# A linear attention and a top-2 expert layer on one core: how TensorE's sequencer reads the expert offsets, and three waits per tile

## The chip, the cores and the metric

The kernel runs on one core of one Trainium2 chip. The metric is device time in microseconds (us) of one execution; several executions are timed and their median is given.

## What is computed

The reference is a transformer-like block on two sequences of 4096 rows of 256 numbers, in float32:

```python
x = layernorm(x + attn(x))          # linear attention: q, k through relu + 1e-6
x = layernorm(x + ffn(x))

def ffn(x):                         # x: 2 sequences x 4096 rows x 256
    logits = x @ router_w.T         # 8 experts
    top_vals, top_idx = top_k(logits, 2)
    top_w = softmax(top_vals)
    y = square(relu(x @ w1[e])) @ w2[e]        # e: 256 -> 512 -> 256
    return sum over the two chosen e of top_w * y
```

Each of the 8192 rows goes through the two experts that its router chose, so there are 16384 pairs of a row and an expert.

## The kernel before

The attention comes first, one sequence after the other. Then the rows are sorted by expert: each sequence gets 71 tiles of 128 slots in DRAM (`x_slots`), where a tile holds rows of one expert only. GpSimd scatters the rows of x to their slots (L438). NS = 142 tiles in all then run through the expert pipeline, which is the part that the change touches.

A tile takes four stages on TensorE, and step s of the pipeline runs stage one of tile s, stage two of tile s-1, stage three of tile s-2 and stage four of tile s-3, in this order:

- `slots_transpose` (matmuls at L675): 4 transposes of the tile's rows, into PSUM. VectorE copies them out (L1363) and counts `t_ev`.
- `first_product` (L687): 6 matmuls of 512 columns with the expert's W1. ScalarE applies relu (L853) and counts `z_ev`.
- `relu_transpose` (L698): 4 float32 transposes. ScalarE squares them (L859) and counts `sq_ev`; VectorE splits the square in two halves (L1387, L1389) and counts `h_ev`.
- `second_product` (L708): 12 matmuls of 256 columns with W2. ScalarE scales by the gate into one of four buffers YS (L874) and counts `y_ev`; GpSimd scatters the buffer to `y_rows` in DRAM (L452). ScalarE writes a buffer again only when the scatter of four tiles before has landed.

All PSUM and SBUF buffers between the stages are double, by the tile's parity. The engines' instructions stand in one stream each, and waits on semaphores are instructions of the stream or ride on one.

Which expert a tile belongs to is known only at run time. VectorE writes EID, one int32 word per tile with the offset of its expert's weights in W1 and W2 (L1277). TensorE's sequencer reads words of EID into registers (`weights_of`, L714 to L718; its instruction is TENSOR_LOAD at L716) and works out the address of each weight operand from them. One such instruction stands at the start of each pass of eight steps. There are 18: three passes are written out (PEEL = 24 steps), a loop makes 14 more (L743), and one is written out for the end. The first reads 7 words from word 0, the loop's read 10 words from word 8i-3, as do the second and the third, and the last reads 9 words from word 133.

Two other things run beside the pipeline. In the first part GpSimd still scatters the rows of the second sequence, two rows' tiles (L438) for each result or two (L452). From step 80 on, VectorE, ScalarE and GpSimd also finish the rows of the first sequence, one block of 128 rows for two steps (`sum_rows` and `sum_scale` in VectorE's stream, `out_sqrt` and `out_apply` in ScalarE's). After the last tile the second sequence's rows are finished (L763 to L765, L918).

Of the kernel before, what the change touches and what calls it, by code (L numbers as in the profile page):

```python
# [5 lines left out]
def linear_attention_then_top2_experts(nc, x_in, w_qkv, w_out, b_out, router_w, w1_in, w2_in, out):  # L6
# [21 lines left out]
    f32, f32r, f16, bf16, i32 = mybir.dt.float32, mybir.dt.float32r, mybir.dt.float16, mybir.dt.bfloat16, mybir.dt.int32  # L28
# [5 lines left out]
    P = 128  # L34
    B, T, D = x_in.shape
    E, _, H = w1_in.shape
    DC, HC = D // P, H // P
    NT = T // P
# [3 lines left out]
    NS = B * ST  # L42
# [18 lines left out]
    with ctx:  # L61
        def sb(name, shape, dt):
            return ctx.enter_context(nc.sbuf_tensor(name, shape, dt))

        def sem(name):
            return ctx.enter_context(nc.semaphore(name))
# [82 lines left out]
        PIDX = sb("PIDX", [P, B, E], i32)  # L149
        SE = sb("SE", [P, E], f32)  # L150
        EIDF = sb("EIDF", [P, NS], f32)
        EID = sb("EID", [P, NS], i32)
        REV = sb("REV", [P, E], f32)
        TOK = sb("TOK", [P, B * NT], f32)
        JROW = sb("JROW", [P, ST], f32)
# [7 lines left out]
        def region(words):  # L163
# [51 lines left out]
        t_mm, t_ev, z_mm, z_ev, rt_mm, sq_ev, h_cp, h_ev, y_mm, y_ev, meta, meta_step = (sem(n) for n in (  # L215
            "t_mm", "t_ev", "z_mm", "z_ev", "rt_mm", "sq_ev", "h_cp", "h_ev", "y_mm", "y_ev", "meta", "meta_step"))
# [274 lines left out]
        def _(pe):  # L491
# [157 lines left out]
            def count_slots(b):  # L649

                pe.wait_ge(mask_rdy, b + 1)
                nc.tensor.matmul(PS[:, 0, COUNTS], UPPER[:], MK[:, :, :].rearrange("p e t -> p (e t)"), start=True, stop=True)
                nc.tensor.matmul(PS[:, 1, COUNTS], ONESB[:], MK[:, :, :].rearrange("p e t -> p (e t)"),
                                 start=True, stop=True).then_inc(cnt_mm, 1)
# [12 lines left out]
            def slots_transpose(j, v, first=False):  # L667
                if v % 2 == 0:

                    pe.wait_ge(s_g[v // 2], 16 * (j // 8 + 1) if isinstance(j, int) else (j - v) * 2 + 16)  # L670
                if not first:
                    pe.wait_ge(t_ev, j - 1)
                for c in range(DC):
                    for s in range(2):
                        last = nc.tensor.transpose(PS16[:, v % 2, (2 * c + s) * P:(2 * c + s + 1) * P],  # L675
                                                   XGH[:, v, s * D + c * P:s * D + (c + 1) * P], ID16[:])
                last.then_inc(t_mm, 1)

            def first_product(j, v, w, first=False):

                pe.wait_ge(t_ev, j + 1)
                if not first:
                    pe.wait_ge(z_ev, j - 1)
                n = 0
                for c in range(DC):
                    for xp, wp in THREE:
                        last = nc.tensor.matmul(PS[:, 2 + v % 2, :], XTF[:, v % 2, (2 * c + xp) * P:(2 * c + xp + 1) * P],  # L687
                                                W1f[:, ds(w + (2 * c + wp) * H, H)],
                                                start=(n == 0), stop=(n == 3 * DC - 1))
                        n += 1  # L690
                last.then_inc(z_mm, 1)

            def relu_transpose(j, v, first=False):
                pe.wait_ge(z_ev, j + 1)
                if not first:
                    pe.wait_ge(sq_ev, j - 1)
                for c in range(HC):
                    last = nc.tensor.transpose(PS[:, 4 + v % 2, c * P:(c + 1) * P], RL[:, v % 2, c * P:(c + 1) * P], ID[:])  # L698
                last.then_inc(rt_mm, 1)

            def second_product(j, v, w, first=False):
                pe.wait_ge(h_ev, j + 1)
                if not first:
                    pe.wait_ge(y_ev, j - 1)
                n = 0
                for c in range(HC):
                    for hp, wp in THREE:
                        last = nc.tensor.matmul(PS[:, 6 + v % 2, 0:D], HHL[:, v % 2, hp, c * P:(c + 1) * P],  # L708
                                                W2f[:, ds(w + (2 * c + wp) * D, D)],
                                                start=(n == 0), stop=(n == 3 * HC - 1))  # L710
                        n += 1
                last.then_inc(y_mm, 1)

            def weights_of(first, n):  # L714

                return nc.values_load_multi_w_load_instructions(  # L716
                    EID[0:1, ds(first, n)], engines=[mybir.EngineType.PE], min_val=0, max_val=(E - 1) * EW,
                    skip_runtime_bounds_check_because="route() counts from 1 to E experts at or before each tile")[1]  # L718

            def step(s, k, w1, w2):  # L720

                known = isinstance(s, int)
                if known and s == COUNT_STEP + 1:
                    pe.wait_ge(cnt_used, 2)
                if not known or s < NS:
                    slots_transpose(s, k, first=known and s < 2)
                if not known or 0 <= s - 1 < NS:
                    first_product(s - 1, (k - 1) % 8, w1, first=known and s - 1 < 2)
                if not known or 0 <= s - 2 < NS:
                    relu_transpose(s - 2, (k - 2) % 8, first=known and s - 2 < 2)  # L730
                if known and s == COUNT_STEP:
                    pe.wait_ge(t_ev, s + 1)
                    count_slots(1)
                if not known or 0 <= s - 3 < NS:
                    second_product(s - 3, (k - 3) % 8, w2, first=known and s - 3 < 2)

            for i in range(PEEL // 8):
                first = max(8 * i - 3, 0)
                w = weights_of(first, 8 * i + 7 - first)
                for s in range(8 * i, 8 * i + 8):  # L740
                    step(s, s % 8, w[max(s - 1, 0) - first], w[max(s - 3, 0) - first])
            ROUNDS = NS // 8
            with pe.Fori(PEEL // 8, ROUNDS) as i:  # L743
                w = weights_of(i * 8 - 3, 10)
                for k in range(8):
                    step(i * 8 + k, k, w[k + 2], w[k])
            first = ROUNDS * 8 - 3
            w = weights_of(first, NS - first)
            for s in range(ROUNDS * 8, NS + 3):
                step(s, s % 8, w[min(s - 1, NS - 1) - first], w[s - 3 - first])  # L750
# [177 lines left out]
        def _(dve):  # L928
# [247 lines left out]
            def then(ins):  # L1176

                ins.then_inc(r_step, 1)
                r_n[0] += 1
                dve.wait_ge(r_step, r_n[0])  # L1180
# [89 lines left out]
            def route_tables_b(b):  # L1270
# [5 lines left out]
                then(V.tensor_scalar(EIDF[:, own], EIDF[:, own], -1.0, None, ALU.add))  # L1276
                V.tensor_scalar(EID[:, own], EIDF[:, own], float(EW), None, ALU.mult).then_inc(eid_rdy, 1)  # L1277

# [245 lines left out]
```

## Time and profile before

| | us |
|---|---|
| median of 3 runs | 969.59 |
| their range | 965.73 to 971.68 |
| span of the profiled execution | 965.2 |
| TensorE busy with matmuls in it | 779.2 (81%) |
| VectorE busy | 616.6 (64%) |
| GpSimd busy | 441.7 (46%) |

The profile is one execution. Its span runs from the first to the last instruction. Times in rows count from the span's start. PE is TensorE's matmuls, PEld its weight loads, PEldq what its sequencer handles alone (waits, register work, the read of EID); DVE is VectorE, ACT ScalarE, POOL GpSimd. Work of PEldq is not counted as busy. The expert pipeline runs from 389 to about 902 us, the attention and the sorting before that, the last rows after it.

### The profile page before, as it was taken

To read this page: it belongs to the slowest core of one execution; us is meant where nothing else is said; L and a number is where in the kernel's file an instruction comes from. 1 tells how busy PE (TensorE), PEld (TensorE's weight loads), DVE (VectorE), ACT (ScalarE), POOL (GpSimd) and SP (SyncE) were. 2 spreads that over 40 slices of the span, in tenths; PEclk is the share of its full clock that TensorE was granted. 3 is DMA by queue.
4 is the path that set the end of the run, shared out by engine and by line. 5 is a ranking of instruction groups with operands and counts; after the bars stand their busy time and mean duration, and the time that the engine had idled before them with its cause. 6 is when DMAs were issued, how large, how long until landed. Compare 5 with 4: busy or idle time off the path is not lost.

```text
span 965.2 us, 18264 instructions
## 1 busy us (share of the span) xinstructions
PE 779.2 (81%) x5102; PEld 600.4 (62%) x5103; DVE 616.6 (64%) x2017; ACT 367.8 (38%) x698; POOL 441.7 (46%) x416
## 2 busy tenths in 40 slices
PE   6676655888869870889899999999999999999564
PEld 5565544676658750567667766666676666767343
DVE  4343334588896694776445444544888888988475
ACT  2322223143411064344334444444555554545224
POOL 0144232333217777124777776223555454545341
PEclk9877777899979995899999999999999999999877
DMA  9611210400002222322344443223343443432465
GB/s 283 202 44 44 77 54 1 122 0 1 1 1 100 105 95 77 95 69 90 125 133 146 134 134 122 70 67 109 120 128 115 131 127 110 135 117 86 150 204 194
DMA packets 78587, 99.35 MB, mean 103 GB/s; under 512 B 9019, under 2 KB 69069, under 8 KB 78544
## 3 DMA queue, kind: packets, MB, share of 16 engines
q1 hardware_dynamic: 64816, 63.91, 22.4%
q0 software_dynamic: 13728, 34.91, 9.7%
q8 instruction: 21, 0.34, 0.2%
q14 instruction: 22, 0.18, 0.1%
HBM read 53.65 MB, written 48.03 MB: 105 GB/s over the span
## 4 chain that ended last, share of the span: by engine, by line
PE 53%; issue 17%; POOL 13%; DVE 10%; ACT 3%; DMA 3%; SPq 0%; POOLq 0%; ACTq 0%; DVEq 0%
PE PS L687 19%; PE PS L708 19%; POOL x_slots L438 7%; PE PS L698 6%; PE PS L675 4%; POOL W L419 3%; PE PS L556 2%; POOL X L407 1%; PE PS L572 1%; DMA W<-y_rows 1%; PE PS L765 1%; DVE X L1088 1%; DMA BB<-in_L_attn_b_out_dram 1%; DVE XT L1013 1%; DVE VAR L1064 1%
## 5 line engine op out<-in xcount | busy, mean ns | idle before, releaser
L452 POOL DMA_INDIRECT y_rows<-Qb,YID x142 | 151.0, 1063 | 227.3 <-ACT Qb L874 215.1
L708 PE MATMUL PS<-W,Qb 128*128 x1704 | 211.4, 274 | 2.0 <-DVE Qb L1389 1.9
L687 PE MATMUL PS<-W,Qb 128*128 x852 | 211.5, 385 | 1.3 <-DVE Qb L1363 0.7
L708 PEld LDWEIGHTS PS<-W,Qb 128*128 128x128 f16 x1704 | 167.4, 99 | 22.1 <-issue 2.8
L438 POOL DMA_INDIRECT x_slots<-X,IDX x128 | 128.7, 1006 | 57.6 <-issue 38.7
L853 ACT ACTIVATE Qb<-PS 128x512 f32<-128x512 f32 x142 | 84.8, 597 | 170.3 <-PE PS L687 170.3
L1387 DVE CAST Qb<-Qb 128x512 f16<-128x512 f32 x142 | 64.4, 453 | 117.8 <-ACT Qb L859 117.5
L687 PEld LDWEIGHTS PS<-W,Qb 128*128 128x128 f16 x852 | 79.3, 99 | 70.6 <-issue 7.0
L572 PE MATMUL PS<-WKR,XT 128*128 128x264 f32 x384 | 72.9, 361 | 56.9 <-ACT XT L774 37.7
L874 ACT ACTIVATE Qb<-PS,GATE 128x256 f32<-128x256 f32 x142 | 67.2, 473 | 111.7 <-PE PS L708 95.6
L572 PEld LDWEIGHTS PS<-WKR,XT 128*128 128x128 f32 x384 | 67.5, 258 | 63.3 <-ACT XT L774 39.5
L675 PE MATMUL PS<-ID,Qb 128*128 128x128 f16 x568 | 55.5, 221 | 60.9 <-issue 30.5
L1389 DVE TENSOR_TENSOR Qb<-Qb 128x512 f16<-128x512 f32 x142 | 98.4, 693 | 4.9
L698 PEld LDWEIGHTS PS<-ID,Qb 128*128 128x128 f32 x568 | 72.2, 143 | 28.1 <-issue 1.4
L698 PE MATMUL PS<-ID,Qb 128*128 128x128 f32 x568 | 86.6, 276 | 0.0
L675 PEld LDWEIGHTS PS<-ID,Qb 128*128 128x128 f16 x568 | 42.6, 99 | 69.5 <-issue 35.7
L859 ACT ACTIVATE Qb<-PS 128x512 f32<-128x512 f32 x142 | 84.1, 592 | 0.8 <-PE PS L698 0.8
L1363 DVE COPY Qb<-PS 128x512 f16<-128x512 f16 x142 | 59.8, 421 | 34.5 <-PE PS L675 30.1
L600 PE MATMUL PS<-X,KS 128*128 128x258 f32 x256 | 58.8, 381 | 0.0
L600 PEld LDWEIGHTS PS<-X,KS 128*128 128x128 f32 x256 | 47.4, 190 | 6.3
L586 PE MATMUL PS<-XT,WQT 128*128 128x512 f32 x192 | 51.1, 414 | 0.0
L407 POOL TENSOR_TENSOR X<-X,BB 128x1024 f32<-128x1024 f32 x12 | 28.3, 2355 | 48.7 <-issue 48.7
(198 smaller groups left out, 1033.8 us busy)
## 6 DMA issues: line engine op xcount, KB each, us to landing
Qb<-x_slots SPq DMA_DIRECT2D x71, 260.0 KB, 2.9
X<-in_L_attn_x_dram SPq DMA_DIRECT2D x16, 512.0 KB, 7.0
KS<-y_rows SPq DMA_DIRECT2D x32, 256.0 KB, 2.8
W<-y_rows SPq DMA_DIRECT2D x16, 512.0 KB, 5.5
out_dram<-STG SPq DMA_DIRECT2D x32, 128.0 KB, 1.7
out_dram<-KS SPq DMA_DIRECT2D x8, 512.0 KB, 3.3
y_rows<-Qb,YID POOLq DMA_INDIRECT x142, 2.5
STG<-in_L_ffn_w_dram SPq DMA_DIRECT2D x8, 256.0 KB, 3.4
```

The costliest lines, as they stand in the source:

```text
L438: nc.gpsimd.indirect_dma_start(out=x_slots, out_offset=bass.IndirectOffsetOnAxis(ap=IDX[:, b, k, t:t + 1], axis=0), in_=X[:, t + b * NT, : ...
L452: nc.gpsimd.indirect_dma_start(out=y_rows, out_offset=bass.IndirectOffsetOnAxis(ap=YID[:, j % 8, :], axis=0), in_=YS[:, v, :], in_offset=N ...
L572: last = nc.tensor.matmul(PS[:, 2 + t % 2, 0:DR], XT[:, xp, c, t * P:(t + 1) * P], WKR[:, wp, c, :], start=(n == 0), stop=(n == 3 * DC - 1))
L600: last = nc.tensor.matmul(PS[:, 6 + m, 0:D + 2], KS[:, u, t, m * P:(m + 1) * P], X[:, gi * GT + t, 0:D + 2], start=(g == 0 and t == 0), st ...
L675: last = nc.tensor.transpose(PS16[:, v % 2, (2 * c + s) * P:(2 * c + s + 1) * P], XGH[:, v, s * D + c * P:s * D + (c + 1) * P], ID16[:])
L687: last = nc.tensor.matmul(PS[:, 2 + v % 2, :], XTF[:, v % 2, (2 * c + xp) * P:(2 * c + xp + 1) * P], W1f[:, ds(w + (2 * c + wp) * H, H)], ...
L698: last = nc.tensor.transpose(PS[:, 4 + v % 2, c * P:(c + 1) * P], RL[:, v % 2, c * P:(c + 1) * P], ID[:])
L708: last = nc.tensor.matmul(PS[:, 6 + v % 2, 0:D], HHL[:, v % 2, hp, c * P:(c + 1) * P], W2f[:, ds(w + (2 * c + wp) * D, D)], start=(n == 0) ...
L853: nc.scalar.activation(RL[:, v % 2, :], PS[:, 2 + v % 2, :], ACT.Relu, scale=R_SCALE).then_inc(z_ev, 1)
L859: nc.scalar.activation(H32[:, v % 2, :], PS[:, 4 + v % 2, :], ACT.Square).then_inc(sq_ev, 1)
L874: nc.scalar.activation(YS[:, v % 4, :], PS[:, 6 + v % 2, 0:D], ACT.Copy, scale=GATE[:, v:v + 1]).then_inc(y_ev, 1)
L1389: V.tensor_tensor(HHL[:, v % 2, 1, :], H32[:, v % 2, :], HHL[:, v % 2, 0, :], ALU.subtract).then_inc(h_ev, 1)
```

## The change

The words of EID are read twelve at a time from word 8i-4 in the loop and in the second and third pass, eight from word 0 in the first, and ten from word 132 in the last. Word 8i-4 lies at a multiple of 16 bytes; EID's row is made two words longer, to a multiple of 16 bytes. Which words a step uses does not change. Besides, three waits of TensorE's stream go: `t_ev` ahead of the transposes, `z_ev` ahead of the first product and `sq_ev` ahead of the relu's transposes. Each of them asks for the state of two tiles before, and a wait of another stage one step earlier in the same stream has asked for it, or for something that comes after it.

```diff
-        EID = sb("EID", [P, NS], i32)
+        EID = sb("EID", [P, 4 * (-(-NS // 4))], i32)
...
                     pe.wait_ge(s_g[v // 2], 16 * (j // 8 + 1) if isinstance(j, int) else (j - v) * 2 + 16)
-                if not first:
-                    pe.wait_ge(t_ev, j - 1)
...
                 pe.wait_ge(t_ev, j + 1)
-                if not first:
-                    pe.wait_ge(z_ev, j - 1)
...
                 pe.wait_ge(z_ev, j + 1)
-                if not first:
-                    pe.wait_ge(sq_ev, j - 1)
...
-                first = max(8 * i - 3, 0)
-                w = weights_of(first, 8 * i + 7 - first)
+                first = max(8 * i - 4, 0)
+                w = weights_of(first, 8 * i + 8 - first)
...
-                w = weights_of(i * 8 - 3, 10)
+                w = weights_of(i * 8 - 4, 12)
                 for k in range(8):
-                    step(i * 8 + k, k, w[k + 2], w[k])
-            first = ROUNDS * 8 - 3
+                    step(i * 8 + k, k, w[k + 3], w[k + 1])
+            first = ROUNDS * 8 - 4
```

## Rows read from the trace of the kernel before

**Rows 1.** The page's first part: span; busy us, share of the span, instructions.
```profile
span 965.2 us, 18264 instructions
PE 779.2 (81%) x5102; PEld 600.4 (62%) x5103; DVE 616.6 (64%) x2017; ACT 367.8 (38%) x698; POOL 441.7 (46%) x416
```

**Rows 2.** Table of waits: who waited for what: total us, times, longest.
```profile
PE PS L675 <- issue: 30.5, 17, 2.8
```

**Rows 3.** Chain of work, whole: start us, us, what; five of fifteen issue pieces.
```profile
469.28 2.82 issue
...
755.88 1.92 issue
784.53 2.02 issue
...
843.64 1.96 issue
874.01 1.66 issue
```

**Rows 4.** Line L716: count, min/median/max ns, starts; then five of the eighteen alone.
```profile
L716 PEldq TENSOR_LOAD <-EID x18: 1443/2502/2850, 368.5 to 873.0; - x18
...
L716 PEldq TENSOR_LOAD <-EID x1: 1443/1443/1443, 368.5 to 368.5; - x1
L716 PEldq TENSOR_LOAD <-EID x1: 2527/2527/2527, 409.9 to 409.9; - x1
L716 PEldq TENSOR_LOAD <-EID x1: 2794/2794/2794, 584.6 to 584.6; - x1
L716 PEldq TENSOR_LOAD <-EID x1: 2410/2410/2410, 755.1 to 755.1; - x1
L716 PEldq TENSOR_LOAD <-EID x1: 2501/2501/2501, 873.0 to 873.0; - x1
```

**Rows 5.** PE in order of time: start us, us, line, op: three tiles' transposes.
```profile
562.79 0.39 PE L675 MATMUL PS<-ID,Qb 128*128 128x128 f16 x4
566.05 0.39 PE L675 MATMUL PS<-ID,Qb 128*128 128x128 f16 x4
...
850.55 0.39 PE L675 MATMUL PS<-ID,Qb 128*128 128x128 f16 x4
```

**Rows 6.** Lines of waits on PEldq, and groups by line: busy, mean ns, idle before.
```profile
L672 PEldq ALU_OP  x14: 32/36/36, 472.0 to 845.5; - x14
...
L683 PEldq EVENT_SEMAPHORE  x126: 51/51/51, 393.7 to 894.3; - x126
...
L696 PEldq EVENT_SEMAPHORE  x140: 51/51/51, 398.6 to 897.6; - x140
...
L687 PE MATMUL PS<-W,Qb 128*128 x852 | 211.5, 385 | 1.3 <-DVE Qb L1363 0.7
L708 PE MATMUL PS<-W,Qb 128*128 x1704 | 211.4, 274 | 2.0 <-DVE Qb L1389 1.9
```

**Rows 7.** Stretches after two gaps: PE, PEld, DVE, ACT, POOL busy, granted clock, DMA.
```profile
786.00:791.00 5.00, 4.46 (x35) 3.25 (x36) 3.17 (x8) 1.99 (x4) 2.05 (x4) 1.00 0.22 73
846.00:851.00 5.00, 5.00 (x29) 3.52 (x28) 2.67 (x7) 1.36 (x3) 1.01 (x2) 0.66 0.08 32
```

**Rows 8.** Stretches with GpSimd full, columns as in rows 7.
```profile
469.00:498.00 29.00, 26.18 (x197) 18.71 (x195) 14.36 (x44) 12.40 (x25) 22.30 (x23) 0.94 0.43 138
...
556.00:584.00 28.00, 26.21 (x209) 19.54 (x208) 13.70 (x40) 12.47 (x24) 21.41 (x22) 1.00 0.42 136
```

**Rows 9.** ScalarE and GpSimd in order of time: one result written, and its scatter.
```profile
586.00 0.47 ACT L874 ACTIVATE Qb<-PS,GATE 128x256 f32<-128x256 f32 x1 [0.82 <-PE PS L708]
...
593.12 1.00 POOL L452 DMA_INDIRECT y_rows<-Qb,YID  x1 [0.30 <-issue]
```

**Rows 10.** VectorE in order of time: first and last of seven tiles' copies.
```profile
763.37 0.42 DVE L1363 COPY Qb<-PS 128x512 f16<-128x512 f16 x1
...
783.58 0.42 DVE L1363 COPY Qb<-PS 128x512 f16<-128x512 f16 x1
```

## The prediction

> **What bounds the kernel now.** I read the page first, for the span (965.2 us) and to see that TensorE is busy for 81% of it, more than any other engine [rows 1]. Then the table of waits, for what TensorE still waits for: 17 times it stands still ahead of a tile's transposes with "issue" as the reason, which means that no other engine kept it, 30.5 us in all [rows 2]. Then the chain of work, for whether these gaps lie on the path: fifteen of them do, from 469.28 to 874.01 us, and they sum to 28.5 us [rows 3]. The two that are missing are the gaps ahead of the second and third written-out pass; they have 30.5 - 28.5 = 2.0 us together.
>
> The line of the read of EID tells what fills a gap [rows 4]. The read that starts at 584.6 takes 2.79 us and ends at 587.39. TensorE has work in its queue until 585.81 (start of that gap in the chain, between those shown), 1.2 us past the start of the read, and goes on at 587.64, 0.25 us after its end. For the read at 755.1 the cover is 0.78 us, since the gap opens at 755.88 [rows 3, 4]. So the sequencer can't feed TensorE while it reads, and each 0.1 us off the read is 0.1 us off the gap until the gap is gone. Between gaps TensorE is the bound: tile follows tile every 3.26 us [rows 5], and its matmuls at L687 and L708 wait 1.3 and 2.0 us in the whole kernel [rows 6].
>
> **The read of EID.** 18 instructions before, 18 after. The first (1443 ns, at 368.5) is done before the first tile's rows are there, so it costs nothing either way. No row shows a read of twelve words, or an unbroken one from a 16-byte boundary with a whole number of 16-byte pieces; this is the unknown of the case, and I bound it. Cheapest: the first read took 7 words in 1443 ns, 206 ns a word, and if that is the price of fetching one 16-byte piece, three pieces take 0.62 us. Dearest: twelve words at the slowest loop read's price (2850 / 10 = 285 ns a word) take 3.4 us.
>
> Between them I ask which count explains the rows best. By words the prices are 206 ns (7 words), 241 to 285 (10 words in the loop) and 278 (9 words): nine words cost as much as ten (2501 against 2410 to 2527), so words alone don't set it. By pieces touched, whole or not: 722 ns for the first (2 pieces), 803 to 950 in the loop (3), 834 for the last (3). By reads, if a piece of which all four words are wanted comes in one and every loose word in one of its own: the first has 1 + 3 = 4 reads (361 ns), the loop 3 + 1 + 3 = 7 (344 to 407), the last 3 + 1 + 2 = 6 (417). The third fits first and loop best, though the last is off by a read. I take it: 0.36 us a read, so 3 x 0.36 = 1.08 us for twelve aligned words and 4 x 0.36 = 1.44 for the last's ten (two pieces, two loose words).
>
> - Two written-out passes: the read falls by about 1.4 us, the gap is 1.0, so all of it goes: 2.0 us.
> - Fourteen loop passes: their reads sum to 36.2 us (2.58 each; smallest, largest and two others in [rows 4]); 36.2 - 14 x 1.08 = 21.1 us. The gaps are longer than what falls (2.79 - 1.08 = 1.71 of 1.83; 2.41 - 1.08 = 1.33 of 1.92), so all of it counts.
> - The last: 2.50 - 1.44 = 1.06 of its 1.66.
>
> Together 24.2 us.
>
> The Trainium skill, page "Runtime: NRT & Kernel Launch", section "Instruction fetch mechanics", says that a register load costs about 200 ns for each register, even in bulk. The first read agrees (206); the loop's reads are dearer (241 to 285). By this rule twelve words take longer than ten, and the change loses; it is a rival below.
>
> **The three waits.** The order of work stays, as each wait is implied by another. What goes is 51 ns a piece on the sequencer (126 at L683, 140 at L696, and some of L672) [rows 6]. It is hidden by TensorE's queue, which inside a pass never runs dry for the sequencer: the whole idle time at L687 and L708 is 3.3 us and is put down to other engines. So nothing inside passes; at most 3.3 us, and no less than 0, as no wait is added. Only at the head of a loop pass does the sequencer stand on the path: there it works out a count for the `t_ev` wait (L672, 14 times, 36 ns [rows 6]) between the end of the read and the first matmul. That step goes with the wait: with its spacing under 0.1 us, 14 times, I take 1 us. The two more words of EID and two more registers cost nothing that a row shows: VectorE writes the same elements.
>
> **The clock.** After four of the fifteen gaps the granted clock falls: 0.66 in the stretch after the gap at 843.64, but 1.00 after the longer one at 784.53 [rows 7, 3]. In the first the tile takes 850.55 - 845.60 = 4.95 us instead of 3.26 [rows 3, 5], 1.69 more, its matmuls partly at 1.2 GHz instead of 2.4. Four times that is at most 6.8, for gaps of 1.96 us and more. After the change the longest gap is about 2.82 - 1.7 = 1.1 us and the common one 0.1 to 0.6. I take 5 of it (0 to 6.8).
>
> **What takes something back.** GpSimd is full from 469 to 584 us: 22.30 us busy and 23 pauses of 0.30 in 29 us, later 21.41 and 22 pauses in 28 [rows 8, 9]. Faster tiles don't make it faster. At its end a result that ScalarE has ready at 586.47 is scattered only at 593.12, 6.65 us late [rows 9]. Up to there the change brings tiles forward by about 4 x 1.5 + 2 x 1.7 = 9.4 us, which makes it 16; ScalarE has four buffers, 4 x 3.26 = 13 us. Some 3 us too much, of which TensorE's double buffers take a part: I count 2 us (0 to 3).
>
> VectorE in the output part: seven copies stand at 763.37 to 783.58 [rows 10], six tiles in 20.21 us with no idle time, so 3.37 us a tile and 26.95 us a pass. The pass now takes 784.53 - 755.88 = 28.65 [rows 3]. VectorE lets it fall by 1.70, and the read gives 1.33, so this cap just doesn't bite.
>
> Sum: 24.2 + 1 + 5 - 2 = 28.2 us. On the profiled execution that gives 965.2 - 28.2 = 937.0. Its span is 4.4 under the median of the runs (969.59), which holds what lies around a span and how runs differ; I take the gain off the median: 941.4.
>
> **Rivals.**
> - *The gain goes to another engine.* Where GpSimd or VectorE delays a stage, the sequencer reaches the read later and loses its cover (0.78 us at 755.1 against 1.2 at 584.6). For it: VectorE has only 0.37 us a pass to spare, and GpSimd is full. Against: ScalarE and TensorE are double buffered. If six late passes and four early ones lose 0.6 us each, 6 us go; about 948.
> - *The price goes by pieces touched.* Words 8i-3 to 8i+6 touch three pieces, words 8i-4 to 8i+7 three. At 722 ns, the first read's price, twelve words take 2.17: 0.4 less than now, 15 x 0.4 = 6 us; at the loop's own price nothing falls. 963 to 969, say 966. For it: nine words cost what ten do. The Trainium skill ("SBUF — State Buffer", "Specifications (TRN2)") gives SBUF lines of 16 bytes with a penalty for each new line; it leads to the same three before and three after. No row here shows whether a sequencer's read goes by them.
> - *The price goes by words: slower.* Each of 16 reads gains two words of 258 ns, 16 x 0.52 = 8.3 us, the last one word more. Gaps grow to about 2.4 us, and if the clock falls after four more of them, 6.8 more. 969.6 + 8.3 + 6.8 - 1 = 984. It decides from the point where a read of twelve takes more than 2.58 us; over 1% slower (9.7 us) needs 3.1, or fewer with the clock. For it: the first read's 206 ns a word. Against: nine words at the price of ten.
>
> **How the numbers follow.** My forecast 0.62, the gain taken by another engine 0.15, by pieces 0.13, by words 0.10. The forecast's own range is 932 (0.62 us a read, all four slow stretches gone, nothing lost to GpSimd) to 951 (1.6 us a read, two slow stretches left). The range for 8 in 10 takes in the first rival and the near end of the second: 930 to 964. A measurement of this kernel can tell about 1%, 9.7 us, from no change: faster by more than that are the first two, 0.77; within it 0.13; slower 0.10.
>
> **What would show it.** Right: L716's rows at 0.6 to 1.5 us; the "issue" gaps ahead of L675 at 3 to 12 us in all instead of 30.5; a clock of 1.00 in the stretches after them; loop passes of 26.3 us early and 27 late. Wrong: L716 at 2.2 us or more; or short reads with new idle time at L687 and L708 that names VectorE, or ScalarE waiting for the scatters' landing for more than its few times now. The forecast hangs on the price of an aligned read, which no row shows.

## The result, and the profile after

| | before | after |
|---|---|---|
| median of 4 runs, us | 968.85 | 938.52 |
| their range | 965.73 to 971.68 | 934.82 to 939.93 |
| span of the profiled execution | 965.2 | 937.9 |

The kernel before ran once more beside the changed one, so its median is of four runs now. The ratio is 0.969, with an interval of 0.966 to 0.973: 3.1% faster. The forecast was 941.4 us for the median and 937.0 for the profiled span. (Lines of code move up by two to six: L675 is now L673, L687 is L683, L698 is L692, L708 is L702, L716 is L710, L874 is L868.)

The page's first part, as in [rows 1]:

```profile
span 937.9 us, 17941 instructions
PE 769.8 (82%) x5102; PEld 592.7 (63%) x5103; DVE 614.0 (65%) x2017; ACT 365.9 (39%) x698; POOL 442.9 (47%) x416
```

The line of the read of EID, and its last read alone (count, min/median/max ns, starts), as in [rows 4]:

```profile
L710 PEldq TENSOR_LOAD <-EID x18: 775/917/1547, 366.7 to 848.8; - x18
...
L710 PEldq TENSOR_LOAD <-EID x1: 1547/1547/1547, 848.8 to 848.8; - x1
```

A typical read takes 0.92 us where it took 2.50, though it fetches two words more. The table of waits (total us, times, longest) shows where that went, and what came instead:

```profile
ACT Qb L868 <- DMA y_rows<-Qb,YID: 45.2, 21, 4.6
...
PE PS L673 <- issue: 7.1, 10, 1.5
...
PE PS L702 <- DVE Qb L1383: 4.0, 6, 1.3
```

The gaps of 30.5 us [rows 2] are down to 7.1, and none is longer than 1.5 us. But ScalarE now waits 45.2 us for scatters to land before it may write a result buffer again; before it was 9.6 us in 4 waits. And TensorE's second product waits 4.0 us for VectorE's split, where it waited 1.9 [rows 6]. To see where the time was won, take the start of a tile's transposes at four places, PE in order of time, of before and of after. The first row is that of the pipeline's start; the others are one tile past the head of the third pass, past the head of the pass in which the output work begins, and past the head of the last pass.

```profile
389.02 1.03 PE L675 MATMUL PS<-ID,Qb 128*128 128x128 f16 x8 [28.18 <-DMA Qb<-x_slots]
...
446.05 0.39 PE L675 MATMUL PS<-ID,Qb 128*128 128x128 f16 x4
...
674.57 0.39 PE L675 MATMUL PS<-ID,Qb 128*128 128x128 f16 x4
...
878.95 0.39 PE L675 MATMUL PS<-ID,Qb 128*128 128x128 f16 x4
```

```profile
389.52 1.03 PE L673 MATMUL PS<-ID,Qb 128*128 128x128 f16 x8 [30.30 <-DMA Qb<-x_slots]
...
443.71 0.39 PE L673 MATMUL PS<-ID,Qb 128*128 128x128 f16 x4
470.81 0.39 PE L673 MATMUL PS<-ID,Qb 128*128 128x128 f16 x4
...
501.59 0.39 PE L673 MATMUL PS<-ID,Qb 128*128 128x128 f16 x4
...
661.94 0.39 PE L673 MATMUL PS<-ID,Qb 128*128 128x128 f16 x4
...
853.65 0.39 PE L673 MATMUL PS<-ID,Qb 128*128 128x128 f16 x4
```

| stretch | before | after | less |
|---|---|---|---|
| start to third pass | 57.03 | 54.19 | 2.84 |
| eight passes ahead of the output work | 228.52 | 218.23 | 10.29 |
| seven passes beside the output work | 204.38 | 191.71 | 12.67 |

That is 25.8 us, nearly all of the 27.3 by which the span fell; the last four tiles take 13.06 us in both. GpSimd scatters rows of the second sequence until 591 us, so beside the first five of the eight middle passes. Two of these stand out: from 470.81 to 501.59 a pass takes 30.78 us, and three passes on, from 554.49 to 582.92, one takes 28.43; the others take 26.3 to 27.1.

### The profile page after: what moved, and what is told of

Read it like the earlier page. It is cut to its first block, busy times and chain, and to the rows that moved or that the text cites. A ratio compares the mean times of both kernels' runs of the same rounds, so it can differ in the third digit from the quotient of the medians.

```text
span 937.9 us, 17941 instructions
## 1 busy us (share of the span) xinstructions
PE 769.8 (82%) x5102; PEld 592.7 (63%) x5103; DVE 614.0 (65%) x2017; ACT 365.9 (39%) x698; POOL 442.9 (47%) x416
## 4 chain that ended last, share of the span: by engine, by line
PE 42%; POOL 20%; issue 17%; DVE 12%; DMA 4%; ACT 3%; SPq 0%; ACTq 0%; POOLq 0%; DVEq 0%
PE PS L683 15%; PE PS L702 15%; POOL x_slots L438 11%; PE PS L692 5%; PE PS L673 3%; POOL W L419 3%; POOL y_rows L452 2%; PE PS L556 2%; POOL X L407 2%; POOL x_slots L445 1%; DMA y_rows<-Qb,YID 1%; PE PS L572 1%; DMA W<-y_rows 1%; DVE X L1082 1%; DVE VAR L1058 1%
## 5 line engine op out<-in xcount | busy, mean ns | idle before, releaser
L702 PE MATMUL PS<-W,Qb 128*128 x1704 | 209.5, 273 | 4.1 <-DVE Qb L1383 4.0
L683 PE MATMUL PS<-W,Qb 128*128 x852 | 208.2, 381 | 1.1 <-DVE Qb L1357 0.7
L702 PEld LDWEIGHTS PS<-W,Qb 128*128 128x128 f16 x1704 | 165.5, 98 | 24.4 <-issue 5.8
L683 PEld LDWEIGHTS PS<-W,Qb 128*128 128x128 f16 x852 | 78.7, 98 | 70.3 <-issue 4.6
L868 ACT ACTIVATE Qb<-PS,GATE 128x256 f32<-128x256 f32 x142 | 67.3, 474 | 131.9 <-PE PS L702 82.5
L692 PEld LDWEIGHTS PS<-ID,Qb 128*128 128x128 f32 x568 | 70.9, 141 | 28.3 <-ACT Qb L847 1.3
L673 PE MATMUL PS<-ID,Qb 128*128 128x128 f16 x568 | 55.3, 221 | 38.7 <-DMA Qb<-x_slots 30.3
L692 PE MATMUL PS<-ID,Qb 128*128 128x128 f32 x568 | 85.3, 273 | 0.8 <-ACT Qb L847 0.8
L673 PEld LDWEIGHTS PS<-ID,Qb 128*128 128x128 f16 x568 | 42.5, 98 | 46.5 <-DMA Qb<-x_slots 30.7
L586 PE MATMUL PS<-XT,WQT 128*128 128x512 f32 x192 | 49.0, 401 | 0.0
```

Of the source, the lines that this page charges most:

```text
L868: nc.scalar.activation(YS[:, v % 4, :], PS[:, 6 + v % 2, 0:D], ACT.Copy, scale=GATE[:, v:v + 1]).then_inc(y_ev, 1)
```

## Experiments

Two theories stand against each other at the start. Mine: the price of a read goes by whole 16-byte pieces and loose words, so twelve words are cheap because they are three whole pieces. Its rivals: by words, or by pieces touched. After the result a second question came up: what keeps some passes at 27 us and more, if a tile takes TensorE 3.27 us (26.1 for eight)? Each ratio below is to runs of the kernel before that were made beside that experiment (their medians are 964.4 to 970.6 us), so kernels of different experiments are compared by their ratios and by stretches of their profiles.

**1. The read alone.** The changed kernel with the three waits put back.

```diff
+                if not first:
+                    pe.wait_ge(t_ev, j - 1)
...
+                if not first:
+                    pe.wait_ge(z_ev, j - 1)
...
+                if not first:
+                    pe.wait_ge(sq_ev, j - 1)
```

> The changed kernel with the three waits put back, so that only the read of EID differs from the kernel before. If the gain is the read's: the reads stay at 0.86 to 1.11 us, and the time is that of the changed kernel plus 0 to 3 us, 938 to 942. If the waits carry a good part of the gain: 950 or more.

Measured: 938.15 us, ratio to before 0.970 (0.965 to 0.976). Its waits and its reads:

```profile
PE PS L675 <- issue: 7.0, 11, 1.3
...
L716 PEldq TENSOR_LOAD <-EID x18: 779/936/1437, 364.8 to 847.3; - x18
```

The read alone gives the whole gain; gaps and reads are those of the changed kernel.

**2. The waits alone.** The kernel before without the three waits (the three removals of the diff, nothing else).

> The kernel before without the three waits, its reads unchanged (10 words from word 8i-3, 2.4 to 2.85 us). If the waits are hidden: 966 to 969, the gaps ahead of the transposes still about 30 us. If they matter: 950 to 960, with the gaps or the idle time inside the passes shorter.

Measured: 963.63 us against 964.40 of the kernel before beside it, ratio 0.998 (0.995 to 1.001). The row of its gaps:

```profile
PE PS L673 <- issue: 31.0, 17, 2.7
```

As long as before (30.5 [rows 2]). The times alone could not tell 1 us, since the interval reaches from 5 us less to 1 us more; but a wait at the head of a pass would lie in these gaps, and they are no shorter here, nor longer in experiment 1 (7.0 against 7.1). The waits cost nothing that can be measured, at the head of a pass either.

**3. Twelve words off the boundary.** The changed kernel, but the loop reads from word 8i-3.

```diff
-                w = weights_of(i * 8 - 4, 12)
+                w = weights_of(i * 8 - 3, 12)
...
-                    step(i * 8 + k, k, w[k + 3], w[k + 1])
+                    step(i * 8 + k, k, w[k + 2], w[k])
```

> The changed kernel, but the loop's passes read twelve words from word 8i-3. If the 16-byte boundary is what makes the read cheap: by words 12 x 0.258 = 3.1 us a read and 975 to 990 us in all; by whole pieces and loose words (3 + 1 + 1 pieces' reads, 6 of 0.36) 2.2 us and 955 to 965. If only the count (a multiple of four) matters: 0.9 us and 936 to 942.

Measured: 984.64 us in one run, beside 964.40. Its reads; then the stretch after its gap at 829.56 (us; PE, PEld, DVE, ACT, POOL busy; granted clock, DMA) and PE in order of time there:

```profile
L710 PEldq TENSOR_LOAD <-EID x18: 791/2934/3405, 363.6 to 890.3; - x18
...
832.00:837.00 5.00, 5.00 (x29) 3.27 (x30) 1.28 (x4) 1.20 (x2) 0.92 (x2) 0.66 0.06 26
...
831.93 0.47 PE L673 MATMUL PS<-ID,Qb 128*128 128x128 f16 x4 [2.37 <-issue]
...
836.88 0.39 PE L673 MATMUL PS<-ID,Qb 128*128 128x128 f16 x4
```

The same twelve words, one word further on, take 2.93 us: 0.24 each, like the ten of before (2.58 / 10 = 0.26). My count (two whole pieces and four loose words, 6 x 0.36 = 2.2 us) falls; off the boundary the price goes by words. The time is also the 984 of the rival "by words", but that is in part luck: this run lies 20.2 us above the kernel before beside it, where the rival had 14.4. Its longer gaps are there (1.96 to 3.07 us ahead of the fourteen loop passes), but after twelve of them a tile takes 4.87 us or more (here 836.88 - 831.93 = 4.95, at a lower granted clock), where the rival counted eight such tiles.

**4. The row's padding.** EID 142 words wide, as before, the reads as in the changed kernel.

```diff
-        EID = sb("EID", [P, 4 * (-(-NS // 4))], i32)
+        EID = sb("EID", [P, NS], i32)
```

> The changed kernel, but EID's row keeps 142 words, so it is no whole number of 16-byte pieces. If only where the read begins and how long it is count: reads of 0.86 to 1.11 us, 936 to 942 us in all. If the row's length counts too: reads of 2.4 us or more and 965 to 985.

Measured: 937.28 us in one run, reads of 782, 920 and 1576 ns (min, median, max). The padding does nothing: all reads are of partition 0, where the padding moves no word.

**5. The price by itself.** Ten more reads ahead of the first pass, while TensorE waits some 28 us for the first rows; the first steps take the same offsets from them. The forms in order of their lines, L731 to L740: 4, 8, 12, 16 words from word 0; 4, 8, 12 from word 1; 7, 10, 11 from word 0.

```diff
+            r4 = ...values_load...(EID[0:1, 0:4], ...)
...
+            u8 = ...values_load...(EID[0:1, 1:9], ...)
```

In a first kernel of this kind no step used the ten reads, and its trace has only the eighteen of L710; it is one more run of the changed kernel, at 937.88 us. What was expected of the ten reads there:

> The changed kernel with ten more reads of EID ahead of the first pass, whose values nothing uses: 4, 8, 12 and 16 words from word 0, 4, 8 and 12 words from word 1, and 7, 10 and 11 words from word 0. They run while TensorE waits 30 us for its first rows, so the time in all stays at 934 to 942 us. Whole pieces from a boundary: 0.68, 0.78, 0.86, 0.95 us (0.09 a piece). From word 1, if every word is fetched alone: 0.8 to 1.0, 1.7 to 2.0, 2.5 to 3.1. From word 0 with a rest: if only the rest is fetched word by word, 7 and 10 words 1.4 to 1.55 and 11 words more than 10 by a word's 0.2 to 0.25; if a rest makes all words single, 1.4 to 1.7 (7), 2.1 to 2.5 (10), 2.3 to 2.8 (11).

With the reads used, twice with the same kernel:

> The price table again, now with values that the first pass uses, so that the reads are in the program: 4, 8, 12 and 16 words from word 0, 4, 8 and 12 from word 1, 7, 10 and 11 from word 0. Whole pieces from a boundary: 0.68, 0.78, 0.86, 0.95 us (0.09 a piece). From word 1, every word fetched alone: 0.8 to 1.0, 1.7 to 2.0, 2.5 to 3.1. From word 0 with a rest: 7 and 10 words 1.4 to 1.55 if only the rest goes word by word, and 11 words a word's 0.2 to 0.25 more than 10; 1.4 to 1.7, 2.1 to 2.5 and 2.3 to 2.8 if a rest makes all words single. In all 934 to 942 us, as the reads fall into TensorE's 30 us wait for its first rows.

> The same kernel once more, for a second look at the same ten reads: whether a price repeats within 0.05 us. In all 934 to 942 us.

Measured, the lines of the reads in the first of the two runs, and last the line of the eighteen reads that the kernel has of its own:

```profile
L731 PEldq TENSOR_LOAD <-EID x1: 526/526/526, 367.9 to 367.9; - x1
L732 PEldq TENSOR_LOAD <-EID x1: 855/855/855, 368.4 to 368.4; - x1
L733 PEldq TENSOR_LOAD <-EID x1: 1018/1018/1018, 369.4 to 369.4; - x1
L734 PEldq TENSOR_LOAD <-EID x1: 1239/1239/1239, 370.4 to 370.4; - x1
L735 PEldq TENSOR_LOAD <-EID x1: 1012/1012/1012, 371.7 to 371.7; - x1
L736 PEldq TENSOR_LOAD <-EID x1: 2296/2296/2296, 372.8 to 372.8; - x1
L737 PEldq TENSOR_LOAD <-EID x1: 3319/3319/3319, 375.2 to 375.2; - x1
L738 PEldq TENSOR_LOAD <-EID x1: 1102/1102/1102, 378.5 to 378.5; - x1
L739 PEldq TENSOR_LOAD <-EID x1: 1120/1120/1120, 379.7 to 379.7; - x1
L740 PEldq TENSOR_LOAD <-EID x1: 1559/1559/1559, 380.9 to 380.9; - x1
...
L710 PEldq TENSOR_LOAD <-EID x18: 596/930/1532, 382.5 to 848.0; - x18
```

From a boundary 4, 8, 12, 16 words take 0.53, 0.86, 1.02, 1.24 us, so each further whole piece adds 0.16 to 0.33. Three words more than a whole piece (L738, 7 words) add 0.58, three more than two pieces (L740, 11) add 0.70, and two more (L739, 10) 0.27, so 11 words cost more than 12. From word 1, 4 words take 1.01, 8 take 2.30 and 12 take 3.32: 0.25 to 0.29 a word, and the whole piece within them is no cheaper. Pieces touched do not set the price either: 8 words from word 1 and 12 from word 0 both touch three. The second run gives the same within 5%, but for 10 words (1.20) and 11 (1.45); the expectation of 0.05 us is missed by the four reads L736, L737, L739 and L740.

The single prices are rough. The same eight words from word 0 take 0.86 at L732, 0.60 as the first pass's own read right after the ten (the smallest of L710 here) and 0.78 in the changed kernel; seven take 1.10 here and 1.44 in the kernel before; ten from a boundary take 1.12 here and 1.55 at the end of the changed kernel. So the expected steps (0.09 us for a further piece, 0.2 to 0.25 for the eleventh word) were not met, and neither the size of a step nor what the sequencer does inside a read is shown. What stands clear of this scatter is a factor of 2.5 and more between the two starts: 8 words in 0.59 to 0.86 us against 2.30 to 2.36, and 12 in 0.84 to 1.12 against 2.88 to 3.41 over all kernels here. The prices look as if a read that starts on a boundary takes whole pieces and then loose words, and one that doesn't takes words only. All starts off the boundary here lie one word past it (word 1, words 8i-3, word 133); whether a start at 8 bytes would do is open.

**6. What stretches the early passes.** The chain of work of the changed kernel in the slow pass (start us, us, what), after ScalarE's row in order of time there:

```profile
492.53 0.47 ACT L868 ACTIVATE Qb<-PS,GATE 128x256 f32<-128x256 f32 x1 [3.35 <-DMA y_rows<-Qb,YID]
```

```profile
490.17 2.71 DMA y_rows<-Qb,YID
...
492.92 0.23 ACT Qb L847
...
493.38 0.61 ACT Qb L853
...
494.47 0.70 DVE Qb L1383
...
495.29 1.50 PE PS L702 x12
496.79 1.53 issue
498.31 0.40 PE PS L673 x4
```

ScalarE waits 3.35 us for a scatter to land before it writes a result. Behind that write, in its stream, stand the relu and the square of other tiles; VectorE's split waits for the square, and TensorE's second product for the split. So TensorE's sequencer gets to its read late and without work in the queue to cover it: the gap is 1.53 us, longer than the read it holds (1.11 us, from 496.81). If GpSimd is the cause, giving it the results sooner must free the passes. So of the work that GpSimd does in turn, three results for two tiles of rows instead of five for four:

```diff
-                for k in range(2 if t % 4 == 3 else 1):
+                for k in range(2 if t % 2 == 1 else 1):
```

> The changed kernel, but GpSimd serves three results for every two tiles' rows of the second sequence instead of five for every four. If GpSimd is what delays the steps 24 to 56 now: ScalarE's waits for a landed scatter (45 us, 21 times) nearly vanish, the steps 26, 32 and 56 fall from 4.9 to 5.8 us to 3.3 to 3.7, and the time falls by 5 to 7 us, to 931 to 934. If those waits are off the path, or the slots of the second sequence come too late for tile 71: no change, 937 to 940, or more.

Measured: 930.36 us, ratio to before 0.964 (0.959 to 0.969). ScalarE's wait, and its tiles at the four places:

```profile
ACT Qb L868 <- DMA y_rows<-Qb,YID: 10.9, 6, 3.0
...
383.86 1.03 PE L673 MATMUL PS<-ID,Qb 128*128 128x128 f16 x8 [27.93 <-DMA Qb<-x_slots]
...
438.58 0.39 PE L673 MATMUL PS<-ID,Qb 128*128 128x128 f16 x4
...
650.28 0.39 PE L673 MATMUL PS<-ID,Qb 128*128 128x128 f16 x4
...
842.07 0.39 PE L673 MATMUL PS<-ID,Qb 128*128 128x128 f16 x4
```

The eight early passes take 211.70 us instead of 218.23, and the wait falls from 45.2 to 10.9. The two long passes carry nearly all of it: both take 26.55 us now. The output passes stay (191.79). The difference is no accident of one execution: the six profiles with short reads at their old place and GpSimd's old order (the changed kernel, experiments 1 and 4, the three runs of 5) have 217.2 to 218.9 us for these passes, and the four with the new order 210.5 to 211.7 (here and in experiments 8 and 9, two of them with the read moved as well). So GpSimd's order cost the changed kernel 6.5 us there. This kernel's span also begins its pipeline 5.7 us earlier, at 383.86; the edit touches nothing ahead of it, and that is no part of the 6.5.

**7. The read where it is covered.** The loop's read put behind the first step's transposes and the relu's transposes of the tile before, so that TensorE has both to do while its sequencer reads.

```diff
+                if read is not None:
+                    relu_transpose(s - 2, (k - 2) % 8)
+                    w = read()
+                    w1, w2 = w[3], w[1]
```

> The changed kernel, but the loop's read stands behind the transposes of its first step, which need no expert; the relu's transposes of that step go ahead of the first product. TensorE then has 0.66 us more in its queue when the read starts. If the rest of the gap is still the read: the gaps fall from 7.1 us to 1 to 3, the first part's passes from 26.4 to 26.2 us, and the time by 2 to 5 us. If the passes are bound by VectorE and GpSimd by now: 937 to 940, no change.

Measured: 937.60 us, ratio to before 0.971 (0.967 to 0.975). The row of its gaps, and that of the first product by line (mean ns, then idle before it):

```profile
PE PS L673 <- issue: 0.7, 1, 0.7
...
L683 PE MATMUL PS<-W,Qb 128*128 x852 | 209.1, 382 | 5.3 <-DVE Qb L1362 2.4 <-issue 1.6
```

The gaps are gone and most of their time is not: the ratio is 0.971, that of the changed kernel 0.969. In the profile the early passes take 215.22 us, 3.0 less than in the changed kernel; the output passes stay at 192.08, though six of their seven gaps of 0.3 to 0.6 us are gone too; and the stretch ahead of both is 1.0 us longer. Idle time at the first product grew from 1.1 to 5.3 us. The two long early passes still take 29.05 and 27.80 us, and ScalarE still waits 49.4 us for scatters: GpSimd holds these passes wherever the read stands.

**8. Both.** Edits 6 and 7 together.

> The two edits before together. If they take from different waits, their gains add: 927 to 932. If the one only uncovers the other's wait: no better than the better of the two.

Measured: 933.28 us, ratio 0.966 (0.962 to 0.970), not told apart from edit 6 alone. Seven of its eight early passes come down to 26.1 to 26.3 us, which is TensorE's own eight tiles, but its output passes still take 27.3 to 27.8. There something else bounds.

**9. One sum taken off VectorE.** In the output part VectorE adds two halves of a row's result (SF); here GpSimd does it. With edit 6:

```diff
+                    nc.gpsimd.tensor_tensor(SF[:, u, :], YG[:, u, 0, :], YG[:, u, 1, :], ALU.add).then_inc(yg_step, 1)
...
-                V.tensor_tensor(SF[:, u, :], YG[:, u, 0, :], YG[:, u, 1, :], ALU.add).then_inc(c_step, 1)
```

> The kernel with three results for two tiles' rows, and with the sum of the output part's two expert results (SF) moved from VectorE to GpSimd: 0.42 us less on VectorE for two tiles, some 0.76 more on GpSimd. If VectorE is what bounds the output part's passes now (27.1 to 27.7 us): they fall to 26.5 to 26.8, and the time by 4 to 6 us, to 924 to 927. If it isn't, or GpSimd's extra work delays the scatters as much: 929 to 932.

and with edits 6 and 7:

> The same with the read behind the first step's transposes. If TensorE bounds the output part once VectorE is relieved, the read's gap shows there again and hiding it pays there as well: passes of 26.1 to 26.3 us throughout, 920 to 924 us. If VectorE still bounds: as without it, 924 to 932.

Measured: 935.38 us, ratio 0.964 (0.959 to 0.970), and 929.10, ratio 0.960 (0.954 to 0.966). VectorE and GpSimd in order of time in the first of the two: one split beside GpSimd's idle time and one beside its sum.

```profile
743.24 0.69 DVE L1387 TENSOR_TENSOR Qb<-Qb 128x512 f16<-128x512 f32 x1
...
746.77 0.80 POOL L487 TENSOR_TENSOR STG<-KS 128x256 f32<-128x256 f32 x1
747.01 1.10 DVE L1387 TENSOR_TENSOR Qb<-Qb 128x512 f16<-128x512 f32 x1
```

An output pass of the second, then one of the changed kernel (columns as in experiment 3):

```profile
788.63:815.90 27.27, 26.81 (x210) 19.87 (x208) 25.07 (x81) 14.80 (x33) 18.00 (x21) 1.00 0.43 134
...
744.45:771.53 27.08, 26.74 (x210) 19.77 (x208) 24.79 (x84) 14.79 (x32) 14.66 (x16) 1.00 0.42 132
```

VectorE has one sum less per block of rows and is as busy as before, 25.07 us of the pass (24.79 in the changed kernel), because what runs beside GpSimd's sums gets longer: from 665 to 850 us 20 splits take 1.10 us in each of the two kernels, and all others, like every one of the changed kernel there, 0.69. The pass stays at 27.27. Without edit 7 the passes even grow: that kernel's output passes take 193.88 us together, with gaps of 0.9 to 1.2 us back ahead of them, and its 935.38 lies above both forecasts (924 to 927 and 929 to 932). Of the kernels 6, 8 and the two of 9, none can be called faster than another by their intervals; 6 and the last have the lowest medians, 930.36 and 929.10, but their intervals overlap the changed kernel's. That edit 6 pays is shown by the stretches, and by the times only in tendency.

## Why the prediction was right, step by step

The forecast of 941.4 us was 2.9 above the median, and 937.0 was 0.9 below the profiled span. The mechanism was as forecast: short reads close the gaps, and the clock holds. That the numbers meet so closely is in part luck, since the runs of one kernel spread over 5 us and three of the terms were off in size and partly cancel. Of the prediction's signs, those of being right came (reads, gaps, clock), but so did one of being wrong: ScalarE waits for scatters 21 times instead of 4.

**The gaps: right.** Forecast 24.2 us off, measured 30.5 - 7.1 = 23.4. A loop read was to take 1.08 us and takes 0.95 (fourteen of them sum to 13.34), the last 1.44 and takes 1.55.

**The rule behind it: half wrong.** "Whole pieces plus loose words" holds only from a boundary (experiment 5). Off it, words alone set the price (experiment 3), so "nine words cost as much as ten" was read too finely: the loop's ten words alone range from 2.4 to 2.85 us, and the single read of nine lies within that. The figure 0.36 us a read was a mean over two kinds of reads, and experiment 5 shows no such single price: a first piece takes 0.53, a further one 0.16 to 0.33. That three times 0.36 comes near the 0.95 of twelve aligned words is in part luck. The rival "by words" was right about the reads of before, and wrong about aligned ones.

**The waits: too much.** Forecast 1 us (0 to 3.3); experiments 1 and 2 find none in the gaps, in either direction.

**The clock: nearly right.** I took 5 of at most 6.8 us. No slow tile is left, so all four went; three of them cost 1.69 us, the one after 472.10 took 4.62 us (476.72 - 472.10) and cost 1.35, so 6.4 in all. After the longest gap of the changed kernel (1.53 us, at 496.79) the granted clock holds, where [rows 7] fell to 0.66:

```profile
500.00:505.00 5.00, 5.00 (x46) 4.05 (x44) 2.38 (x8) 2.65 (x5) 3.85 (x4) 1.00 0.33 117
```

**What GpSimd took back: mis-sized.** Forecast 2 us (0 to 3), measured 6.5 (experiment 6). The sum of lateness against four buffers was right in kind, but I let "TensorE's double buffers take a part". The buffers don't help here: ScalarE's stream is in order, so its wait for a scatter also holds the relu and the square of other tiles, and the sequencer then arrives late at its read and has no cover. The stretch from 486 to 516 us in the changed kernel (first) and in experiment 6, whose pipeline is 5.7 us further on by then; for before see [rows 8]:

```profile
486.00:516.00 30.00, 28.21 (x223) 20.59 (x222) 15.67 (x46) 12.72 (x25) 22.99 (x24) 1.00 0.39 133
```

```profile
486.00:516.00 30.00, 29.71 (x236) 21.92 (x234) 15.81 (x48) 14.03 (x27) 22.99 (x24) 1.00 0.44 144
```

GpSimd is as full in both (22.99 us), but with more of that time on scatters of results (10.96 us against 8.50) TensorE gets 236 matmuls done in place of 223. My rival "the gain goes to another engine" named this loss of cover and gave 6 us for it, GpSimd and VectorE together; it came on top of the rest, not in its place.

**VectorE's cap: a little low.** Forecast 26.95 us a pass, which "just doesn't bite" where the read lets the pass fall to 28.65 - 1.33 = 27.32. The output passes take 27.1 to 27.7 (191.71 / 7 = 27.39), and it does bite: they stay there with the gap gone (experiments 7 and 8). The stretch of [rows 10] was six tiles inside one pass. It left out a break that VectorE has once a pass, ahead of a copy, and that is put down to no other engine. The table of waits for VectorE, changed kernel, from 680 to 850 us, whole:

```profile
DVE Qb L1357 <- issue: 2.8, 7, 0.5
DVE Qb L1381 <- ACT Qb L853: 0.2, 1, 0.2
```

Six of the seven are this break, 0.39 to 0.46 us once a pass: 26.95 + 0.43 = 27.38, close to the 27.39. Otherwise VectorE hardly waits; the rest of what its busy time leaves of a pass (24.79 of 27.08 us, experiment 9) is spread over 84 instructions, under 0.03 us each. That VectorE is the bound there rests on this lack of waits and on these passes not moving; taking one of its sums away didn't shorten them, for the reason shown in experiment 9, so a direct proof is missing.

**The sum as measured.** The gaps without GpSimd's part are 30.5 - 4.7 = 25.8 us (4.7 is what experiment 6 has left), the clock gives 6.4, and GpSimd takes 6.5: 25.7, against 25.8 in the pipeline. The other 1.5 us of the span lie ahead of it and behind it. Across the kernels here its start alone moves between 383.9 and 390.5 us with no edit ahead of it, so that is put down to no cause.

## What to carry to other kernels

When a sequencer stands in the chain as "issue", look at its own reads: start them on a 16-byte boundary and take whole pieces, even if that fetches words nobody wants (12 words took 1.02 us, 11 took 1.56). A gap that opens an engine's queue is worth its own length only as long as the next engine has room; ask for each in-order stream what stands behind its wait. A count that fits three kinds of read with one free number is a guess: bound it, and measure the disputed price by itself where idle time hides the test.

## What the runs showed of the hardware

- A register read of SBUF by TensorE's sequencer: from a 16-byte boundary 12 words in 1.02 us, from one word further on 3.32 (3.26 in the second run). The Trainium skill, "Runtime: NRT & Kernel Launch", section "Instruction fetch mechanics", gives about 200 ns for each register even in bulk; the page speaks of loads from HBM. Off the boundary the runs are a little above that (0.25 to 0.29 us a word); on it they are far below (1.02 / 12 = 0.085), and the measurement decides.
- VectorE's split of the square (two inputs of 128x512 in SBUF) takes 0.69 us alone and 1.10 beside a sum on GpSimd (experiment 9, 20 of 20 splits). The Trainium skill, "SBUF — State Buffer", section "Who interferes with whom", says that a VectorE instruction with two SBUF inputs contends with a GpSimd instruction that reads SBUF; the trace agrees.
- The granted clock fell after 4 of the 15 longest gaps of before (those four were 1.96 to 2.82 us, the others 1.54 to 2.06), after 12 of 14 in experiment 3 (1.96 to 3.07 us), and after none of the changed kernel's, up to 1.53 us. Length alone does not decide: in experiment 2 the tile after a gap of 2.66 us was not slow and those after two of 2.14 were. What tells such gaps apart stays open.
